# Expert stage: tile weights fetched by SyncE at a register address, gathered rows used later, top-two further behind

## What was changed

SyncE fetches each tile's weights in place of GpSimd: it reads the expert's number from SBUF into a register and issues two ordinary transfers at that address. VectorE's plan therefore leaves the expert's number instead of row numbers. The work on gathered rows moves to later tiles: the weighing from the tile in which the last gather is issued to one tile after it, the mixing from one to two, the rstd from one to three, the last norm from two to four, and the store of a chunk from two tiles to five. VectorE takes the top-two three chunks behind the norm instead of two, with three PSUM buffers for the logits in place of two.

```diff
...
 
+        def fetch_weights(g):
+            b, i = divmod(g, NT)
+            k = g % NW
+            if g >= NW:
+                sp.wait_ge(y_ready.sem, y_ready.at(0, g - NW + 1))
+                sp.sem_inc(sp_ticks.sem, 1)
+            if i == 0:
+                sp.wait_ge(slot_ready.sem, slot_ready.at(0, 2 * (b + 1)))
+                sp.sem_inc(sp_ticks.sem, 1)
+            e = nc.sync.value_load(wrow[0:1, b, i:i + 1], min_val=0, max_val=NE - 1)
+            sp.dma_start(w1s[:, k, :].bitcast(F32), w1tab[bass.ds(e * P, P), :]).then_inc(w_loaded[k].sem, 16)
+            sp.dma_start(wbuf[:, k, :], wtab[bass.ds(e * P, P), :]).then_inc(w_loaded[k].sem, 16)
+
         def load_x(g):
...
 
+        for k in range(2):
+            sp.wait_ge(w_stored[k].sem, 2 * uses(2, k, NE))
+            sp.sem_inc(sp_ticks.sem, 1)
         for g in range(3):
+            fetch_weights(g)
             load_x(g)
         for g in range(ALL):
             if g + 3 < ALL:
                 load_x(g + 3)
             if g >= 2:
                 store_y(g - 2)
-            if g >= NT + 2 and g % NT - 2 in MIX_AT:
-                store(MIX_AT[g % NT - 2])
+            if g + 3 < ALL:
+                fetch_weights(g + 3)
+            if g >= NT and g % NT - 5 in MIX_AT:
+                store(MIX_AT[g % NT - 5])
         store_y(ALL - 2)
         store_y(ALL - 1)
         for c in range(BC):
-            if c not in [MIX_AT[i] for i in MIX_AT if i + 2 < NT]:
+            if c not in [MIX_AT[i] for i in MIX_AT if i + 5 < NT]:
                 store(c)
...
 
-        def load_weights(g):
-            b, i = divmod(g, NT)
-            k = g % NW
-            if g < NW:
-                for j in range(2):
-                    pool.wait_ge(w_stored[j].sem, 2 * uses(2, j, NE))
-                    pool.sem_inc(pool_ticks.sem, 1)
-            else:
-                pool.wait_ge(y_ready.sem, y_ready.at(0, g - NW + 1))
-                pool.sem_inc(pool_ticks.sem, 1)
-            if i == 0:
-                pool.wait_ge(slot_ready.sem, slot_ready.at(0, 2 * (b + 1)))
-                pool.sem_inc(pool_ticks.sem, 1)
-            nc.gpsimd.indirect_dma_start(out=wbuf[:, k, :], out_offset=None, in_=wtab,
-                                         in_offset=bass.IndirectOffsetOnAxis(wrow[:, b, i:i + 1], 0)) \
-                .then_inc(w_loaded[k].sem, 16)
-            nc.gpsimd.indirect_dma_start(out=w1s[:, k, :].bitcast(F32), out_offset=None, in_=w1tab,
-                                         in_offset=bass.IndirectOffsetOnAxis(wrow[:, b, i:i + 1], 0)) \
-                .then_inc(w_loaded[k].sem, 16)
-
         def rstd_expert(g):
...
                 scatter(0, n)
-        for g in range(4):
-            load_weights(g)
         for g in range(ALL):
             b, i = divmod(g, NT)
             units = scatters_at(i) if b == 0 else gathers_at(i)
             for n in units[:len(units) // 2]:
                 scatter(1, n) if b == 0 else gather(0, n)
-            if g >= 1 and g + 3 < ALL:
-                load_weights(g + 3)
             if g >= 1:
                 rstd_expert(g - 1)
-            if b == 1 and i - 1 in MIX_AT:
-                rstd_last(MIX_AT[i - 1])
+            if b == 1 and i - 3 in MIX_AT:
+                rstd_last(MIX_AT[i - 3])
             for n in units[len(units) // 2:]:
                 scatter(1, n) if b == 0 else gather(0, n)
         rstd_expert(ALL - 1)
         for c in range(BC):
-            if c not in [MIX_AT[i] for i in MIX_AT if i + 1 < NT]:
+            if c not in [MIX_AT[i] for i in MIX_AT if i + 3 < NT]:
                 rstd_last(c)
...
                 take(g + 2)
-            if f == 3 and b == 1 and i in MIX_AT:
-                weigh_first(MIX_AT[i])
+            if f == 3 and b == 1 and i - 1 in MIX_AT:
+                weigh_first(MIX_AT[i - 1])
         squares(ALL - 1)
+        for c in range(BC):
+            if c not in [MIX_AT[i] for i in MIX_AT if i + 1 < NT]:
+                weigh_first(c)
         for c in range(BC, NTC):
...
             dve.wait_ge(routed.sem, routed.at(0, c + 1))
-            logits = Hb[:, c % 2, 0:TT * NE].rearrange("p (t e) -> p t e", e=NE)
+            logits = Hb[:, c % 3, 0:TT * NE].rearrange("p (t e) -> p t e", e=NE)
             for t in range(TT):
...
             dve.wait_ge(plan.sem, plan.at(0, n + 4))
-            before = Hb[:, 2, 0:NE * BT].rearrange("p (e t) -> p e t", t=BT)
-            total = Hb[:, 2, NE * BT:2 * NE * BT].rearrange("p (e t) -> p e t", t=BT)
+            before = Hb[:, 3, 0:NE * BT].rearrange("p (e t) -> p e t", t=BT)
+            total = Hb[:, 3, NE * BT:2 * NE * BT].rearrange("p (e t) -> p e t", t=BT)
             flat = cum[:, :, :].rearrange("p e t -> p (e t)")
-            nc.vector.tensor_tensor_scan(flat, ones[:, :], Hb[:, 2, NE * BT:2 * NE * BT], 0.0, ALU.mult, ALU.add) \
+            nc.vector.tensor_tensor_scan(flat, ones[:, :], Hb[:, 3, NE * BT:2 * NE * BT], 0.0, ALU.mult, ALU.add) \
                 .then_inc(plan.sem, 1)
...
             planned(n + 17)
-            nc.vector.tensor_scalar(owner[:, :], owner[:, :], float(NE - 1), float(P), ALU.min, ALU.mult) \
+            nc.vector.tensor_scalar(owner[:, :], owner[:, :], float(NE - 1), None, ALU.min) \
                 .then_inc(plan.sem, 1)
             planned(n + 19)
             for k in range(2):
                 nc.vector.reduce_sum(posf[:, k, :], pick[:, k].rearrange("p e t -> p t e"), axis=mybir.AxisListType.X) \
                     .then_inc(plan.sem, 1)
             planned(n + 20)
-            nc.vector.tensor_scalar(wrow[:, b, :], owner[:, :], iota_p, None, ALU.add).then_inc(slot_ready.sem, 1)
+            nc.vector.tensor_copy(wrow[:, b, :], owner[:, :]).then_inc(slot_ready.sem, 1)
             planned(n + 22)
...
             first = b * BC
-            for c in range(first, first + BC + 2):
+            for c in range(first, first + BC + 3):
                 if c < first + BC:
                     stats(c)
                 if first <= c - 1 < first + BC:
                     make_xln(c - 1)
                     if built:
                         weights(c - 1 - first)
-                if first <= c - 2 < first + BC:
-                    top2(c - 2)
+                if first <= c - 3 < first + BC:
+                    top2(c - 3)
 
...
                 low_x(g + 2)
-            if b == 1 and i - 1 in MIX_AT and g < ALL:
-                last_norm_due = MIX_AT[i - 1]
-                mix(last_norm_due)
             if b == 1 and i - 2 in MIX_AT and g < ALL:
-                last_norm(MIX_AT[i - 2])
+                mix(MIX_AT[i - 2])
+            if b == 1 and i - 4 in MIX_AT and g < ALL:
+                last_norm(MIX_AT[i - 4])
         scale(ALL - 1)
         for c in range(BC):
-            if c not in [MIX_AT[i] for i in MIX_AT if i + 1 < NT]:
+            if c not in [MIX_AT[i] for i in MIX_AT if i + 2 < NT]:
                 mix(c)
-            if c not in [MIX_AT[i] for i in MIX_AT if i + 2 < NT]:
+            if c not in [MIX_AT[i] for i in MIX_AT if i + 4 < NT]:
                 last_norm(c)
...
             pe.wait_ge(taken.sem, taken.at(0, c + 1))
-            pe.wait_ge(topi_ready.sem, topi_ready.at(0, TT * (c - 1)))
+            pe.wait_ge(topi_ready.sem, topi_ready.at(0, TT * (c - 2)))
             for t in range(TT):
-                last = nc.tensor.matmul(Hb[:, c % 2, NE * t:NE * t + NE], xlnT[:, P * t:P * t + P], router[:, :],
+                last = nc.tensor.matmul(Hb[:, c % 3, NE * t:NE * t + NE], xlnT[:, P * t:P * t + P], router[:, :],
                                         start=True, stop=True)
             last.then_inc(routed.sem, 1)
 
         def ranks(b):
             pe.wait_ge(plan.sem, plan.at(0, PLAN * b + 4))
             picked = both[:, :, :].rearrange("p e t -> p (e t)")
-            nc.tensor.matmul(Hb[:, 2, 0:NE * BT], tri[:, :], picked, start=True, stop=True)
-            nc.tensor.matmul(Hb[:, 2, NE * BT:2 * NE * BT], ones[:, 0:P], picked, start=True, stop=True) \
+            nc.tensor.matmul(Hb[:, 3, 0:NE * BT], tri[:, :], picked, start=True, stop=True)
+            nc.tensor.matmul(Hb[:, 3, NE * BT:2 * NE * BT], ones[:, 0:P], picked, start=True, stop=True) \
                 .then_inc(ranks_mm.sem, 1)
...
```

## What the kernel has to compute

```python
x = x + layernorm(mamba_both_ways(layernorm(x)))
x = x + layernorm(moe(layernorm(x)))

def moe(x):                                  # 8192 tokens, 8 experts, top 2
    gate_vals, gate_idx = top_k(x @ router_w, 2)
    gates = scatter(softmax(gate_vals), gate_idx)
    h   = gelu(x @ w1[e] + b1[e])            # 128 -> 512, for each expert e
    out = h @ w2[e] + b2[e]                  # 512 -> 128
    y_e = norm(x + out) * gamma[e] + beta[e]
    return sum_e y_e * gates[:, e]
```

## The kernel as it stood

| engine | busy us | share of span | from 2600 to 2700 us | from 2800 to 2900 us |
|---|---|---|---|---|
| TensorE, matmuls | 2282.2 | 73% | 90.64 | 62.76 |
| VectorE | 2584.1 | 83% | 46.16 | 38.95 |
| ScalarE | 1540.8 | 49% | 52.06 | 36.90 |
| GpSimd | 2103.0 | 67% | 80.05 | 53.34 |
| granted TensorE clock | 0.868 | | 1.00 | 0.80 |

### One profiled run, no edit

One profiled execution on the slowest core, in us unless ns is written; L12 is line 12 of the kernel. 1 busy time (PEld: TensorE's weight loads), 2 busy tenths in 40 slices (PEclk: granted clock), 3 DMA queues, 4 the chain that ended last, 5 costly groups with the idle time before them and its releaser, 6 DMA issues. The chain is left out here.

```text
span 3120.4 us, 35526 instructions
## 1 busy us (share of the span) xinstructions
PE 2282.2 (73%) x8313; PEld 1090.4 (35%) x8313; DVE 2584.1 (83%) x3968; ACT 1540.8 (49%) x2698; POOL 2103.0 (67%) x1630
## 2 busy tenths in 40 slices
PE   4788777788888878787788787888874339886530
PEld 2233333333333333333333233333322238775530
DVE  3999999999999999999999999999994544444343
ACT  4556556555555565555556465556531015453320
POOL 2777768676767776777767676766662477755566
PEclk8989999888989998999889898989975559998875
DMA  6111111111111111111111111111113256664522
GB/s 207 48 28 27 28 39 43 34 29 34 41 41 34 34 27 35 34 38 31 42 34 34 35 39 43 28 34 28 34 27 95 86 198 191 206 216 128 156 76 64
DMA packets 123421, 204.92 MB, mean 66 GB/s; under 512 B 18188, under 2 KB 60424, under 8 KB 122888
## 3 DMA queue, kind: packets, MB, share of 16 engines
q1 hardware_dynamic: 104456, 128.39, 15.6%
q0 software_dynamic: 18496, 62.11, 6.5%
q10 hardware_dynamic: 256, 12.06, 1.2%
HBM read 98.67 MB, written 48.78 MB: 47 GB/s over the span
## 5 line engine op out<-in xcount | busy, mean ns | idle before, releaser
L488 POOL TENSOR_TENSOR hs<-hs,Crep 128x1024 f32<-128x1024 f32 x512 | 1239.9, 2423 | 349.3 <-DVE hs L946 328.2
L696 ACT ACTIVATE D<-D,negA 128x512 f32<-128x512 f32 x1024 | 673.8, 660 | 766.3 <-PE D L1161 751.3
L1171 PE MATMUL U<-stackU,sel 128*128 128x512 f32 x1024 | 639.4, 630 | 135.5 <-DVE dbx L931 116.0
L1161 PE MATMUL D<-stackD,sel 128*128 128x512 f32 x1024 | 508.1, 496 | 303.9 <-DVE hs L946 300.8
L931 DVE TENSOR_TENSOR dbx<-U,Brep 128x512 f32<-128x512 f32 x1024 | 679.2, 670 | 36.8 <-PE U L1171 36.5
L946 DVE TENSOR_TENSOR_SCAN hs<-D,carry,dbx 128x512 f32<-128x512 f32 x512 | 649.7, 1272 | 18.7 <-PE Y L1183 18.5
L946 DVE TENSOR_TENSOR_SCAN hs<-D,dbx 128x512 f32<-128x512 f32 x512 | 618.2, 1210 | 5.1 <-PE Y L1183 3.5
L1171 PEld LDWEIGHTS U<-stackU,sel 128*128 128x128 f32 x1024 | 208.3, 204 | 693.0 <-DVE dbx L931 467.9
L1161 PEld LDWEIGHTS D<-stackD,sel 128*128 128x128 f32 x1024 | 210.4, 205 | 627.8 <-DVE hs L946 583.4
L1183 PE MATMUL Y<-hs,red 128*32 128x512 f32 x2048 | 312.4, 682 | 3.7 <-POOL hs L488 3.7
L2004 PE MATMUL Ob<-wbuf,hT 128*128 128x128 f32 x1472 | 210.2, 288 | 85.8 <-ACT hT L1684 85.2
(11 more groups left out here) (204 smaller groups left out, 3277.5 us busy)
## 6 DMA issues: line engine op xcount, KB each, us to landing
stackD<-dhi SPq DMA_DIRECT2D x128, 128.0 KB, 2.3
stackD<-dlo SPq DMA_DIRECT2D x128, 128.0 KB, 2.4
stackU<-uhi SPq DMA_DIRECT2D x128, 128.0 KB, 2.3
stackU<-ulo SPq DMA_DIRECT2D x128, 128.0 KB, 2.4
xtile<-xg_scratch SPq DMA_DIRECT2D x46, 256.0 KB, 3.3
yg_scratch<-ytile SPq DMA_DIRECT2D x46, 256.0 KB, 2.3
xn<-in_L_attn_x SPq DMA_DIRECT2D x8, 512.0 KB, 3.9
x<-in_L_attn_x SPq DMA_DIRECT2D x8, 512.0 KB, 5.0
```

Of the source, the lines that this page charges most:

```text
L488: nc.gpsimd.tensor_tensor(h, h, Crep[:, u % 2:u % 2 + 1, :].to_broadcast([P, 2, CH]), ALU.mult) \
L696: nc.scalar.activation(D[:, k, :], D[:, k, :], ACT.Exp, scale=negA[:, at:at + 1]) \
L1161: nc.tensor.matmul(D[:, to, :], sel[:, k, :], stackD[:, q, :], start=True, stop=True) \
L1171: nc.tensor.matmul(U[:, s % 2, :], sel[:, k, :], stackU[:, q, :], start=True, stop=True) \
```

## Measured

The edit saved 2.7% of the run time.

The kernel after takes 3036.7 us (median of 4 runs, 3035.14 to 3039.81) against 3123.14 us before: a ratio of 0.9726, 95% interval 0.9709 to 0.9742, 86 us less. The profiled execution took 3038.07 us, its span is 3036.3 us.

What follows compares the result with a forecast made beforehand. The prediction took waits between engines, not one engine, to bound the kernel where the change acts. Its terms, -70 - 10 - 8 + 2 + 4 = -82 us, gave 3042 us, range 3022 to 3080.

Steps and rivals of the forecast that it cites:

- The mechanism of the second batch's stalls: Second batch: ScalarE takes gathered rows in the tile issuing the last gathers; no gelu runs, TensorE waits 69.6 us for hT.
- the ring: Second batch: ScalarE stands for its own tile's gathers, up to 10.4 us; GpSimd for the mix before next gathers, 7.7 us.
- "These stalls should go nearly whole", -70 us: Second batch: using rows later removes the stalls, so 792 matmuls take 130 us instead of 200.
- The weights off GpSimd, -10 us in the first batch: First batch: 92 weight issues of 0.99 and 0.96 us leave GpSimd, whose scatters pace part of TensorE's gaps: -10 us.
- The top-two, -8 us: First batch's preparation: eight waits for the router's product, 1.7 us each, get shorter, part moving to other links: -8 us.
- The start, +2 us: At the start, x of the second tile queues behind 0.98 MB of weights, costing about 2 us.
- The end, +4 us: At the end, more of the last chunks' work is left over before the second batch's gathers, costing 4 us.
- The slower side, SyncE's queue pacing the tiles at 10.5 us: All 46 tiles: register load, weight fetch and row traffic on SyncE's queue pace them: 3160 us; chance of slower 0.04.

## Review

### Why the prediction was right, and where its terms were off

The main cause of the 86 us is the later use of the gathered rows: with that alone the kernel took 3064.6 us against 3129.8, and tiles 28 to 46 (of 46 in all, the last 23 the second batch's) took 148.4 us instead of 210.6, no more than with the whole change (150.1).

- **The mechanism of the second batch's stalls: right.** It was forecast that ScalarE stands for the rows in the very tile in which GpSimd issues the last gathers, that no gelu runs then, and that TensorE waits for it. In tiles 28 to 46 ScalarE waited 57.3 us for rows before and 0.3 us after. With the weighing alone put back into the tile of the last gathers, 35.2 us returned. The forecast told only half of the ring: GpSimd also stood 47.8 us for the mix of the chunk ahead, which made its next gathers late. Put back alone, while the weighing stayed a tile later, that wait cost 2.9 us, which is within what two traces differ, so it mattered mainly through ScalarE's. With every use as early as before and only the weights moved the stretch took 192.4 us, 42.4 more than with the whole change. So the other moves (mixing, rstd, last norm, stores) account for about 7 us beside the weighing's 35.2, and the weights on GpSimd, where the stalls stood, for the remaining 18.1. Mixing, last norm and stores weren't tried alone.
- **"These stalls should go nearly whole", -70 us: too much by 10.** The forecast took the second batch to reach the first batch's pace, and that step missed. The stretch gained 60.5 us, and TensorE still waits 19.7 us for the gelu. Tiles there take 8.3 us on average (150.06 / 18), not the 7.62 us of tiles 2 to 28. The chain of the kernel after shows what stands there now:

```profile
2793.09 1.14 DVE acc L1882 x4
2794.28 0.10 issue
2794.38 0.88 DVE st L1887 x4
2795.31 0.09 issue
2795.40 0.38 DVE mv L1891 x3
2795.78 0.60 DVE Ob L1860
2796.41 0.70 DVE res L1863
2797.26 0.09 issue
2797.35 1.06 ACT sq L1687 x7
2798.41 0.58 ACT hT L1679
2799.04 1.16 PE Ob L2001 x8
```

VectorE's mix and its statistics (2.7 us) stand ahead of the tile's residual, ScalarE's squares wait for the residual, and the gelu and TensorE wait behind the squares. This is read from the chain; moving the mix within VectorE's order wasn't tried.

- **The weights off GpSimd, -10 us in the first batch: right in cause, near in size.** With the weights alone moved, tiles 2 to 28 took 198.1 us instead of 206.1, and the first tiles 22.9 instead of 26.5. The forecast called TensorE the limit of the first batch, and only its gaps GpSimd's. But the chain of the kernel before (the work that ended last, followed back) runs there through GpSimd: its rstd stands on it at uneven steps, 8.45 us on average from 2606 to 2716 us. That of the kernel after has TensorE's products 7.62 us apart:

```profile
2606.28 1.04 POOL es L1593
...
2615.45 1.04 POOL es L1593
...
2623.41 1.04 POOL es L1593
```

```profile
2617.55 1.16 PE Ob L2001 x8
2625.18 1.16 PE Ob L2001 x8
2632.80 1.16 PE Ob L2001 x8
```

An indirect fetch held GpSimd 0.99 and 0.96 us for each of the two transfers; issued by SyncE they show 0.34 us each in its queue, and landed 4.3 and 3.5 us later (4.2 and 5.4 before). The Trainium skill (DMA: Bandwidth & Descriptors, "Issuing engines are not separate DMA queues") says that issuing from another engine saves only the time it takes to initiate the transfer, which it calls usually small beside the transfer. The trace agrees that this time was small beside the landing, but here it lay on the chain that paced the tiles. It was also not all that changed: GpSimd stood 20.2 us in tiles 2 to 28 for a free weights buffer ahead of its fetches, and TensorE 3.0 us for w1's weights, and both waits went with the fetches. What each of them was worth, the runs don't show.

- **The top-two, -8 us: mis-sized, it was -17.0.** The forecast took the wait for the router's product as 1.7 us a chunk, a mean over both batches, and counted on part of it moving elsewhere. In the first batch it was 20.4 us over 8 chunks (2.6 each), in the second 6.4. Almost all of the first was won: the step from chunk to chunk fell from 6.2 us to 3.4, and with this part alone the preparation of the first batch took 44.6 us instead of 61.6.
- **The start, +2 us: right.** It was put down to x of the second tile, which comes behind that tile's weights on SyncE. From the first scatter to the first product it took 2.3 us more, and the chain of the kernel after goes through the load of that x, issued 0.38 us after the second of that tile's weight fetches and landed 5.7 us later (2.7 is the median of all loads of x). **The end, +4 us: not seen;** from the last tile's rstd to the end it took 1.6 us less, within what the other traces differ there (110.4 to 115.3).
- **The slower side, SyncE's queue pacing the tiles at 10.5 us, didn't come:** tiles 2 to 28 ran at 7.62 us, TensorE busy 183.55 of 198.20 us. The forecast worked out its 10.5 us from no row.

The total was met closely (3042 forecast, 3036.7 measured), in part by luck, because the terms that were off cancel. The forecast had 10 us too much for the stalls, and the untouched Mamba stage was 5 us longer in the profiled execution (it ended between 2398.9 and 2404.6 us in all the traces). Against this the top-two won 9 us more than forecast and the weights 2, and the end came out 6 better, with 1.6 us won in place of 4 lost.

The parts measured alone, 67.0, 37.9 and 23.8 us by their ratios (later use, weights, top-two), add up to far more than the whole. The traces from the first statistics to the end add up: 59.9, 31.4 and 16.4 us, 107.7 together, against 89.1 for the whole change. Of the 18.5 us between, 18.1 are what the weights alone win in tiles 28 to 46 and the later use wins anyway. The ratios give some 7 us more for each part, about what separates the runs of before taken beside the parts (median 3129.83 us) from those beside the whole change (3123.14).

### What to carry to other kernels

Where an engine that feeds the bottleneck also does side work on data from a slow producer, look in its waits for the side work's inputs: using the data one stage later, with the same buffers, was worth 62.1 us of a stretch of 210.6 here, and no instruction had to be faster. When two engines wait in turn, put back one wait at a time: here ScalarE's alone brought back 35.2 us and GpSimd's alone 2.9. A mean wait over two phases hides the phase in which it is the limit, so size it from the phase's own window.

### What the runs showed that was not expected

With the rows used later and the weights still on GpSimd, tiles 28 to 46 took 148.4 us, no more than the 150.1 us with the weights moved, though GpSimd was busy for 114.65 us of them instead of 87.83: its load had been expected to pace these tiles at about 8.5 us each, and they took 8.2. And the stalls cost TensorE more than the waiting: its mean granted clock was 0.85 of full speed in this stretch before, 0.91 with ScalarE's weighing of the rows put back into the tile of the last gathers, and 0.98 after, and its busy time for the same work 136.10, 135.71 and 126.72 us.
